# Fewer units prepared ahead, shorter engine leads and three scalar operations rewritten, in a transformer layer on one core

## What was changed

`PREPARED` goes from 16 units to 12, and the three leads from 14, 10 and 9 to 12, 9 and 8. ScalarE's first stretch of prepared units is still eight (`2 * TB`, where it was `PREPARED // 2`). Three operations of VectorE on 128x1 columns, which took two or three tensors, are written as `tensor_scalar`, with the other columns as per-partition scalars; they compute the same.

```diff
-TURN_LEAD, HIGH_LEAD, LOW_LEAD = 14, 10, 9
+TURN_LEAD, HIGH_LEAD, LOW_LEAD = 12, 9, 8
 REFILL = 12
-PREPARED = 16
+PREPARED = 12
...
-            turned_highs_to(NC + PREPARED // 2)
+            turned_highs_to(NC + 2 * TB)
             x_probs(NCTX - 1)
             turned_highs_to(NC + PREPARED)
...
-            link(nc.vector.scalar_tensor_tensor(out=x_tot[:, 1:2], in0=x_tot[:, 0:1], scalar=x_shrink[:],
-                                                in1=x_sum[:, NCTX - 1:NCTX], op0=ALU.mult, op1=ALU.add))
+            link(nc.vector.tensor_scalar(x_tot[:, 1:2], x_tot[:, 0:1], x_shrink[:], x_sum[:, NCTX - 1:NCTX],
+                                         ALU.mult, ALU.add))
             link(nc.vector.reciprocal(x_scale[:, 1:2], x_tot[:, 1:2]))
-            link(nc.vector.tensor_tensor(x_scale[:, 0:1], x_scale[:, 1:2], x_shrink[:], ALU.mult))
+            link(nc.vector.tensor_scalar(x_scale[:, 0:1], x_scale[:, 1:2], x_shrink[:], None, ALU.mult))
...
                 elif n == 1:
-                    link(nc.vector.tensor_tensor(row_sum[:, 1:2], x1_sum[:, 0:1], x1_sum[:, 1:2], ALU.add))
+                    link(nc.vector.tensor_scalar(row_sum[:, 1:2], x1_sum[:, 0:1], x1_sum[:, 1:2], None, ALU.add))
```

## What the kernel has to compute

```python
def reference(x, ctx, w_qkv, w_dense, W_gate, W_up, W_down):
    x = x + xattn(layernorm(x), ctx)            # softmax(q ctx^T) ctx
    x = x + attn(layernorm(x), w_qkv, w_dense)  # 32 heads, 8 KV heads of 128, causal
    x = x + ffn(layernorm(x), W_gate, W_up, W_down)  # silu(gate) * up, then down
    return x
```

## Where the time went without the edit

| what | before |
|---|---|
| median of 3 runs | 157.5 us (157.27 to 157.59) |
| the profiled execution's own time | 157.32 us |
| span of the profile | 155.5 us |
| TensorE busy | 149.6 us, 96% |
| VectorE busy | 101.7 us, 65% |
| ScalarE busy | 96.2 us, 62% |
| GpSimd busy | 75.7 us, 49% |
| granted TensorE clock, mean | 1.00 |
| chain that ended last, TensorE's share | 82% |

### Profiler output for the unedited kernel

How to read it: one execution, slowest core, us unless ns; L and a number is a source line. 1 busy time by engine, 2 the same in 40 slices (tenths; PEclk the granted TensorE clock), 3 DMA queues, 4 the chain that set the end, 5 groups by cost and what they waited for, 6 DMA issues and landing times.

```text
span 155.5 us, 2513 instructions
## 1 busy us (share of the span) xinstructions
PE 149.6 (96%) x817; PEld 110.2 (71%) x819; DVE 101.7 (65%) x254; ACT 96.2 (62%) x220; POOL 75.7 (49%) x70
## 2 busy tenths in 40 slices
PE   6799999999999999999999999999999998999993
PEld 2598887446656768878786877778697784455992
DVE  0778779798789195797878878887843245114232
ACT  3445559925028785996959869595977111997320
POOL 2010000599618779497796969879697101000000
DMA  5999999999999999999999999999999998000002
GB/s 143 318 393 347 219 227 228 226 227 228 227 228 227 224 228 224 225 227 223 225 226 223 224 227 220 219 223 212 250 237 238 236 261 181 4 0 0 0 2 67
DMA packets 66445, 31.36 MB, mean 202 GB/s; under 512 B 23040, under 2 KB 64256, under 8 KB 66432
## 3 DMA queue, kind: packets, MB, share of 16 engines
q1 hardware_dynamic: 66288, 30.94, 98.9%
q10 hardware_dynamic: 144, 0.26, 0.5%
HBM read 25.43 MB, written 0.26 MB: 165 GB/s over the span
## 4 chain that ended last, share of the span: by engine, by line
PE 82%; issue 7%; DMA 3%; DVE 2%; POOL 2%; ACT 1%; SPq 1%; POOLq 0%; DVEq 0%
PE bank L475 11%; PE bank L490 9%; PE bank L492 9%; PE bank L491 9%; PE bank L648 8%; PE bank L425 8%; PE bank L538 7%; PE bank L590 5%; PE bank L607 4%; PE bank L381 3%; DMA raw<-in_ctx 3%; PE bank L671 2%; PE bank L669 2%; POOL wt_lo L356 2%; PE bank L409 1%
## 5 line engine op out<-in xcount | busy, mean ns | idle before, releaser
L356 POOL TENSOR_TENSOR wt_lo<-turned_split,wt_hi 128x512 fp32r<-128x512 f32 x58 | 72.9, 1289 | 33.9 <-ACT wt_hi L702 33.7
L702 ACT ACTIVATE wt_hi<-turned_split 128x512 fp32r<-128x512 f32 x58 | 34.6, 622 | 4.0 <-PE bank L486 2.8
L831 DVE STREAM_TRANSPOSE turned_split<-raw 128x512 f32<-128x512 f32 x50 | 32.7, 683 | 0.0
L490 PE MATMUL bank<-wt_hi,xT_hi 128*128 128x512 f32 x44 | 22.6, 514 | 0.0
L772 ACT ACTIVATE p_sb<-p_sb,s_negmax 128x128 f32<-128x128 f32 x32 | 12.5, 391 | 8.8 <-DVE s_negmax L951 8.8
L492 PE MATMUL bank<-wt_hi,xT_lo 128*128 128x512 f32 x44 | 17.4, 395 | 0.0
L491 PE MATMUL bank<-wt_lo,xT_hi 128*128 128x512 f32 x44 | 17.2, 392 | 0.0
L694 ACT ACTIVATE wt_hi<-bank 128x512 fp32r<-128x512 f32 x16 | 9.3, 598 | 10.6 <-PE bank L381 6.8
L475 PE MATMUL bank<-turned_whole,xT_full 128*128 128x512 f32 x28 | 14.1, 595 | 0.1
L831 DVE STREAM_TRANSPOSE turned_whole<-raw 128x512 f32<-128x512 f32 x18 | 12.2, 681 | 1.5 <-DMA raw<-in_L_attn_w_dense 1.3
L838 DVE TENSOR_TENSOR wt_lo<-bank,wt_hi 128x512 fp32r<-128x512 f32 x16 | 10.7, 686 | 3.2 <-ACT wt_hi L694 3.2
(11 more groups left out here) (136 smaller groups left out, 294.0 us busy)
## 6 DMA issues: line engine op xcount, KB each, us to landing
raw<-in_L_attn_w_qkv SPq DMA_DIRECT2D x36, 256.0 KB, 6.8
raw<-in_L_attn_w_dense SPq DMA_DIRECT2D x32, 256.0 KB, 6.9
raw<-in_ctx SPq DMA_DIRECT2D x3, 1024.0 KB, 9.8
ffn_wt<-in_L_attn_w_qkv SPq DMA_DIRECT2D x12, 256.0 KB, 6.9
raw<-in_ctx SPq DMA_DIRECT2D x4, 256.0 KB, 4.0
x_sb<-in_x ACTq DMA_DIRECT2D x1, 256.0 KB, 3.7
out<-raw SPq DMA_DIRECT2D x2, 128.0 KB, 1.8
ffn_wt<-in_L_ffn_W_gate SPq DMA_TRANSPOSE x1, 13.2
```

What stands on the lines that cost most here:

```text
L356: nc.gpsimd.tensor_tensor(wt_lo[:, n_split[u] % WT_SLOTS, :], turned(u), wt_hi[:, n_split[u] % WT_SLOTS, :].bitcast(F32), ALU.subtract).th ...
L490: nc.tensor.matmul(dst[:], hi, w_hi, start=first, stop=False)
L702: nc.scalar.activation(wt_hi[:, n_split[u] % WT_SLOTS, :], turned(u), ACT.Copy).then_inc(turned_hi_ready, 1)
L831: nc.vector.transpose(turned(u).rearrange("p (j b) -> p j b", b=32), part).then_inc(unit_turned, 1)
```

## On the chip

The edit saved 0.5% of the run time.

| what | before | after |
|---|---|---|
| median of 22 runs each | 157.64 us (157.1 to 158.79) | 157.12 us (156.33 to 159.02) |
| the profiled execution's own time | 157.32 us | 156.94 us |
| span of the profile | 155.5 us | 155.1 us |
| pause of TensorE at the norm of x1 | 2.58 us | 2.15 us |

The ratio of after to before is 0.995, with a 95% interval of 0.9928 to 0.9971: faster by 0.5%, which is 0.79 us of 157.64 (0.46 to 1.13 us); the two medians by themselves lie 0.52 us apart. The pause is counted here from the semaphore that tells of TensorE's last late product (40.76 us before, 40.80 after) to its first product with weights (43.34 and 42.95).

What follows compares the result with a forecast made beforehand. The prediction took TensorE to bound the kernel behind the norm of x1, leaving only the pause at the norm to gain from. It summed 157.5 - 0.1 = 157.4 us, with 156.9 to 157.8 in 8 cases of 10.

Steps and rivals of the forecast that it cites:

- the place: TensorE's pause at the norm of x1, from its last late product at about 40.74 us, holds what is left to gain.
- the step that bounded the gain: At the norm, VectorE's last third waits for TensorE until about 41.2 us, so some 0.1 us reach the end.
- the sum's 0.25: In the pause at the norm, VectorE's 128x1 sum, 0.46 us before, would be about 0.25 us shorter.
- shorter leads can take nothing away: Behind the norm TensorE is busy 10.00 us of 10.00, so shorter leads gain nothing and could only bring waits.
- GpSimd's overlap: At the norm, GpSimd would be done near 37.5 us rather than 41.24, leaving VectorE the pause to itself.
- The other side: First blocks after the norm: GpSimd falls behind, TensorE waits 1.2 us less slack, about 158.2 us; chance of slower 0.15.

## Afterwards

### Why the prediction was wrong

The prediction said 157.4 us, with a range of 156.9 to 157.8 and most of its chance on no change. The measured median of 157.12 us lies in the range, but a gain of 0.1 us was forecast, and the ratio of 0.995 (0.9928 to 0.9971) is a gain of 0.79 us (0.46 to 1.13). That the time fell into the range is no merit of the mechanism, which allowed for a tenth of a microsecond.

**The main cause.** With twelve units prepared VectorE's first late sum begins 0.10 us behind TensorE's products, where it began 0.51 us behind, and the 128x1 sum that follows takes 0.21 us rather than 0.46. Together that is 0.66 us less on VectorE; 0.26 us of it goes into a wait of its last sum for TensorE, and the other 0.40 us are nearly all of what TensorE's pause at the norm loses in the traces of before and after, from 2.58 to 2.15 us. TensorE is 0.39 us ahead from there to the end. The shorter leads keep that gain: twelve units with the long leads took 1.000 (0.9975 to 1.0026) and 0.9999 (0.997 to 1.0028) of the time before, in two kernels whose traces have the same short pause, and twelve units with the short leads and the old operations took 0.9973 (0.9957 to 0.9988). That the long leads lose it by the landing of weights is borne out by leaving two quadrants of one block of weights out of the loads: the long leads then took 0.9941, as the short ones did (0.9937).

**Right: the place.** The prediction put all that could be won into the pause at the norm, and in the traces of before and after so it was. GpSimd was to be done near 37.5 us, and was at 37.56. The rewritten 128x1 sum was to take 0.21 us, and did.

**Wrong: the step that bounded the gain.** The prediction took the last third of the late sums to be bound by TensorE, at 40.7 + 0.5 = 41.2 us, because the first third's sum began 0.5 us behind its products; so only 0.1 us of the sum's 0.25 could reach the end. Those 0.5 us were no price of a hand-over. After the change the hand-over took 0.10 us, and the last third began at 40.89 us. The 0.46 us in the chain of waits were "issue", time in which VectorE waited for nothing that the profile shows. Four idle memsets put ahead of the sum in the changed kernel brought the 0.46 us back (pause 2.34 us, ratio 0.9968): the delay sits at a place of VectorE's program, and sixteen prepared units had moved the first sum onto it. Even then the last third began 0.28 us behind its products, and the pause was 0.24 us below that of before: with the late start in place, nearly all of the sum's 0.25 us reached the end, and not 0.1.

**Wrong: "shorter leads can take nothing away".** TensorE is busy for 10.00 of 10.00 us, and from that the prediction took the leads to be worth nothing. By themselves no gain of theirs was found (0.9991, 0.9971 to 1.0012). But the steps were near a second bound: the stream of loads. In one kernel with the long leads that began the weights 0.49 us ahead of before, VectorE waited 1.09 us for a block of dense weights ahead of the attention's work, and 0.40 us of the lead were lost near 112 us. With the whole change VectorE comes to that block two steps later, at 107.09 us, and does not wait. A part that is worth nothing alone was what the other part needed.

**A wait that the prediction passed over, and that cost nothing in the trace before.** VectorE's last turned units before the norm waited 0.34 us for the weights of the fourth block, and its early sum came 0.53 us after its products; but that sum was over at 38.49 us, and the first late sum's products came at 38.98. In the kernel with the short leads alone that wait was 0.71 us and cost nothing either: the pause of 2.86 us there comes of the late start, 0.51 us, and of a 128x1 sum of 0.73 us. Only in the kernel with the three operations alone, in an execution of 159.21 us, did a wait of 1.44 us for that block hold up the sums, and the pause was 3.18 us. Twelve units need one block less ahead of the norm: VectorE then stood idle 3.94 us before its early sum, and the pause was 2.15 us in all six traces with twelve units in which the first sum was not moved back. With sixteen units the changing length of the 128x1 sum can account for a gain above the 0.43 us of the one pair of traces; the landing was seen to cost in that one execution alone. How much of the 0.79 us either brings was not measured. The kernel with twelve units, short leads and the old operations gained 0.27% (0.12 to 0.43%), which is 0.43 us of 157.75; by the plain medians it gained 0.55 us and the whole change 0.52, so no difference between the two is shown.

**GpSimd's overlap** was real. With two tensors the 128x1 sum took 0.46 and 0.73 us while GpSimd worked, and ended both times within 0.02 us of GpSimd's last low part; it took 0.16 us while GpSimd was idle, and with the scalar column 0.21 us either way. The Trainium skill, "SBUF — State Buffer", section "Who interferes with whom", says that a VectorE instruction with two SBUF inputs contends with a GpSimd instruction that reads SBUF; the traces agree, with those numbers. Beside the late start the overlap cost 0.30 us of the pause: with VectorE as before and GpSimd stopped at twelve units the pause was 2.28 us, where it was 2.58. With twelve units GpSimd is idle there, so the rewriting was not needed for the short pause: without it the pause was 2.15 us and the ratio 0.9973, with it alone the ratio was 0.9992 (0.9963 to 1.002).

**The other side** that the prediction named, GpSimd falling behind in the first blocks, did not come: no wait of TensorE for a low part is in the trace after.

**What stays open.** The give-back itself is seen in one trace only. The two kernels with twelve units and long leads were profiled in executions whose TensorE had begun 0.3 and 0.4 us late and reached the weights only 0.13 and 0.03 us ahead of before; they lost nothing. That they lose in others rests on their times and on the kernels with fewer loads. The kernel before was not timed with fewer loads, so how much of the 0.6% that these brought the long leads is the wait taken away, and how much any kernel would gain, is not known. What the 0.46 us at VectorE's place are is not known either.

### What to carry to other kernels

An engine that works in program order and runs ahead waits for the loads of what it runs ahead to, and all that stands behind those waits on it comes late: how far it may run ahead is a choice of which load it can be caught by, even if the engine that bounds the kernel shows no idle time. Before a gap between a semaphore and the next instruction is taken for the price of a hand-over, compare it with other hand-overs of the same engine (0.10 us here, not 0.5). Where a part of a change is worth nothing alone, try it with the others, since a gain at one place can be held back by a bound that it comes close to.

### What the runs showed of the hardware

- VectorE's 64th recorded instruction (all that the profile records of the engine counted in order), where it is a late sum that had waited for a semaphore, began 0.46 us after that wait was over in four traces of four in which VectorE had stood waiting for TensorE (before, the leads alone, VectorE as before with GpSimd stopped, and four more memsets), with GpSimd at work or idle and with twelve or sixteen units turned; where the first sum was the 60th it began within 0.1 us. In ten of the eleven traces an 8 KB transfer of the queue that carries instructions begins 1.8 to 3.6 us after the 64th instruction, in the eleventh 0.9 us. That the two belong together is an inference; the transfer begins after the delay is over, so it is not what the sum waited for. The Trainium skill, "Runtime: NRT & Kernel Launch", section "Instruction fetch mechanics", says that crossing a block of instructions is mostly hidden; if this is such a crossing, it was not hidden here.
- TensorE's transposes of the second block began between 10.07 and 11.53 us in the eleven traces, with TensorE's program the same throughout. That spread of 1.46 us moves a whole execution and is larger than the gain of this change, 0.79 us: the span of a single execution misleads.
